# Two edits in an attention and expert kernel: the order of ScalarE's work, and how token weights reach all partitions

## Chip, cores and metric

The kernel runs on one Trainium2 chip, on all 8 NeuronCores, each with its own sequence of 512 tokens and no traffic between cores. The metric is the device time of the slowest core in microseconds (us); lower is better. The median of 3 runs before the change is 299.05 us (298.83 to 300.2).

## What is computed

Four layers, each with a layer norm ahead of it, one behind it and a residual around it, all in float32, for a block of 512 tokens x 128 channels per core:

```python
x = x + ln(attn0(ln(x)))   # 16 heads of 64, 4 key/value heads, rotary, causal
x = x + ln(ffn0(ln(x)))    # shared expert + 8 routed experts, top 2, 128 -> 512 -> 128
x = x + ln(attn1(ln(x)))   # 16 heads of 8, no mask
x = x + ln(ffn1(ln(x)))    # 4 routed experts, top 2, 128 -> 512 -> 128, router with a hidden layer
# of each expert layer:
acc = acc + we[:, None] * ffn(xf, w1, b1, w2, b2)   # we: the token's weight for this expert
```

All tokens go through all experts; `we` is zero for those that were not chosen.

## The kernel before, in words

Everything stays on chip: tokens, weights and activations are in SBUF, products in the 8 banks of PSUM. Each engine has one program written out by hand, and engines meet at semaphores. The stages are a (first attention), b (nine experts: expert 0 is the shared one, with weight 1), c (second attention) and d (four experts). fp32 products are made as three products of rounded parts ("high" and "low"), so each hidden activation is rounded by ScalarE (ACT, L1103, hidh) and its rest is formed by VectorE (DVE, L1395, hidl).

**Stage a.** The work is 24 units: 8 pairs of heads, and for each pair three groups of query blocks (`PIECES`, u = 0, 1, 2), so u0 is one block of 512 keys, u1 two blocks of 384 and 128 keys, u2 one block of 256 keys. Each unit has two heads, s = 0 and 1. A unit goes through five steps: scores (PE, L629), maxima (DVE, L1288), exponentials (ACT, L1038), transposes (PE, L651) with their copy to SBUF (ACT, L1048, tile ptt), product with the values (PE, L664) and its copy (DVE, L1304), product with the output weights (PE, L680), and the sum into yacc (DVE, L1318). PE's turn n is: scores(n+1), output(n-3), values(n-2), transposes(n-1). ACT's turn n is:

```python
if n + 1 < UNITS:
    a_softmax(n + 1)      # both heads
if n >= 1:
    a_transposed(n - 1)   # both heads
```

Transposes and output products share a ring of three PSUM banks, in the order out(n-3, 0), out(n-3, 1), turned(n-1, 0), turned(n-1, 1), so out(n-3, 1) takes the bank of turned(n-2, 0) and has to wait until ACT has copied that one (`ring_free`). values(n-2) waits for both copies of turned(n-2).

**Stages b and d.** PE's order is up(e+2), down(e+1), up(e+3) and so on: up makes the 512 hidden rows of an expert in 4 quarters of 3 products x 512 columns, ACT applies GELU to each quarter (L1099) and rounds pairs of quarters (L1103), DVE forms the rests (`hidden_rest`, L1395), down multiplies back (12 products) into a y bank. DVE's `add_expert` multiplies y by the token weights, tile combb (L1416), and adds it to acc (L1421). combb holds the weight of each token in all 128 partitions, in four slots. The last expert (`last_down`) is cut in halves by columns, and its sum is turned back to tokens on PE (`tokens`, L782), where the norm and the next stage begin.

**Token weights before.** DVE computes the routing (`routing_weights`) and splits the weights in a rounded part and a rest (tile split, 2n columns per block of tokens). PE transposes them (`comb_rows`, L749), ACT copies them (L1109, tile combt, 2n partitions). For each routed expert one PE product with a broadcast column of `pick` spreads the row over 128 partitions (`comb_over`, L761, 512 columns), and DVE (`comb_copy`, L1401) or ACT (L1119 for the last expert of b, L1172 for experts 2 and 3 of d) copies it to combb. There are 8 such products in b and 4 in d. combt is also the stationary operand for the second biases (L797, L798).

**Queues.** SP issues the loads of weights; its last ones before the output are the expert weights of d (f1w), at the end of stage a. DVE's order in b is hidden_rest(e+1, both halves), comb_copy(e+1), add_expert(e). In d it is hidden_rest(2), comb_copy(0), add_expert(0), comb_copy(1), add_expert(1), hidden_rest(3, both halves), add_expert(2), add_expert(3). last_down in d waits for hidden_rest(3, 0).

Of the kernel before, what the change touches and what calls it, by code (L numbers as in the profile page):

```python
# [18 lines left out]
ACT = mybir.ActivationFunctionType  # L19
# [6 lines left out]
P = 128  # L26
# [37 lines left out]
def sandwich_kernel(nc, io):  # L64
    with ExitStack() as ctx:
# [49 lines left out]
        pick0, pick1 = sb("pick0", [2 * N0, N0], F32R), sb("pick1", [2 * E1, E1], F32R)  # L115
# [16 lines left out]
        split = sb("split", [P, NB, 2 * N0], F32R)  # L132
# [40 lines left out]
        combt = sb("combt", [2 * N0, T], F32R)  # L173
# [59 lines left out]
        f_cb_ps, f_cb, f_y, f_read = ({k: sem(f"{n}_{k}") for k in "bd"} for n in ("cbps", "cb", "y", "yread"))  # L233
        f_acc, f_last, f_back = ({k: sem(f"{n}_{k}") for k in "bd"} for n in ("acc", "last", "back"))
        d_rh_ps, d_rh, d_cb = sem("d_rh_ps"), sem("d_rh"), sem("d_cb")
        b_cb = sem("b_cb")
# [29 lines left out]
        def norm_count(which, half):  # L266
# [3 lines left out]
        FFN = {"b": dict(n=N0, routed=E0, first=1, b1=f0b1, rb=r0b, b2h=f0b2h, b2l=f0b2l, pick=pick0,  # L270
                         gelu=ACT.Gelu_apprx_tanh),
               "d": dict(n=E1, routed=E1, first=0, b1=f1b1, rb=r1b2, b2h=f1b2h, b2l=f1b2l, pick=pick1,
# [22 lines left out]
        def y_bank(e):  # L295
            return 4 + e % 2

        def last_bank(k, h):

            e = FFN[k]["n"] - 1  # L300
            return comb_bank(k, e - 1) if h else y_bank(e)

        def comb_bank(k, e):

            return 6 + (e - FFN[k]["first"]) % 2

# [13 lines left out]
        def _(sp):  # L320
# [78 lines left out]
        CONST_PICK = CONST_SEL + 2  # L399

        CONST_ALL = CONST_PICK + 3
# [3 lines left out]
        def _(pool):  # L405
# [133 lines left out]
        def _(pe):  # L539
# [191 lines left out]
            def down(k, e):  # L731

                if e >= 2:
                    pe.wait_ge(f_read[k], e - 1)
# [9 lines left out]
            def comb_rows(k):  # L744

                n = FFN[k]["n"]
                pe.wait_ge(f_split[k], 1)
                for t in range(NB):
                    last = pe.transpose(ps[0:2 * n, LOGIT_BANK[k], t * P:t * P + P],  # L749
                                        split[:, t, 0:2 * n].bitcast(F32), ident[:])  # L750
                last.then_inc(f_ct_ps[k], 1)

            def comb_over(k, e):

                n, m = FFN[k]["n"], e - FFN[k]["first"]
                if m == 0:
                    pe.wait_ge(f_ct[k], 1)
                    pe.wait_ge(const, CONST_PICK)
                if m >= 2:
                    pe.wait_ge(f_cb[k], m - 1)  # L760
# [254 lines left out]
        def _(act):  # L1015
# [14 lines left out]
            def a_softmax(n):  # L1030
# [3 lines left out]
                for s in range(2):  # L1034
# [7 lines left out]
            def a_transposed(n):  # L1042
# [3 lines left out]
                for s in range(2):  # L1046
# [123 lines left out]
            for e in (2, 3):  # L1170
                act.wait_ge(f_cb_ps["d"], e + 1)
                act.activation(combb[:, e % 4, :], ps[:, comb_bank("d", e), :], ACT.Copy).then_inc(d_cb, 1)  # L1172
# [3 lines left out]
        def _(dve):  # L1176
# [182 lines left out]
            def routing_weights(k):  # L1359
# [20 lines left out]
                whole = rt["comb"][:, :, 0:n]  # L1380
                link(dve.tensor_copy(split[:, :, 0:n], whole))
# [16 lines left out]
            def comb_copy(k, e):  # L1398
                m = e - FFN[k]["first"]
                dve.wait_ge(f_cb_ps[k], m + 1)  # L1400
                dve.tensor_copy(combb[:, e % 4, :], ps[:, comb_bank(k, e), :]).then_inc(f_cb[k], 1)  # L1401
                dve.wait_ge(f_cb[k], m + 1)

            def add_expert(k, e):

                dve.wait_ge(f_y[k], e + 1)
# [226 lines left out]
```

## Time and profile before

| | us |
|---|---|
| median of 3 runs | 299.05 |
| the profiled execution, its own time | 298.64 |
| its span, slowest core (core 3) | 296.8 |
| spans of the 8 cores | 295.4 to 296.8 |
| mean granted TensorE clock of the cores | 0.985 to 0.992 |

Stages on the profiled core: a ends at about 113 us with the norm behind it, b at about 178, c at about 253, d at 292. The span runs from the first to the last instruction; the device time has 1.8 us more around it. PE is matrix products, PEld the loads of its stationary operand, DVE VectorE, ACT ScalarE, POOL GpSimd, SPq the DMA issues of SyncE. A bracket at the end of a row of the timeline is the engine's idle time before that row and what ended it. An fp32 product is recorded as two rows, so x8 of L680 are 4 products.

### The profile page before, as it was taken

Reading aid. Unit: us, or ns where it says so; the run is one execution under the profiler, and the core shown is the slowest. Engines: PE = TensorE matmul, PEld = TensorE weight load, DVE = VectorE, ACT = ScalarE, POOL = GpSimd, SP = SyncE. Lnnn points to the kernel's source line nnn. Section 1 sums busy time; section 2 is a strip of 40 time slices with the busy share of each in tenths; the row PEclk is TensorE's granted clock in tenths of the full one; section 3 lists DMA queues with packets and bytes.
Section 4 is the critical chain, followed back from the end, with each engine's and each line's share of the span. In section 5 each row is a group of like instructions: output and inputs, shape, how many; then the busy total and the mean of one; then the engine's idle time right before and its main releaser. Section 6 shows DMA issues by size and latency. Waiting matters only on the chain.

```text
span 296.8 us, 4857 instructions; the slowest of 8 cores (295.4 to 296.8 us)
## 1 busy us (share of the span) xinstructions
PE 270.9 (91%) x1717; PEld 179.4 (60%) x1717; DVE 194.6 (66%) x437; ACT 183.0 (62%) x375; POOL 116.1 (39%) x105
## 2 busy tenths in 40 slices
PE   6897898898898886999999999998999999899993
PEld 2563675676676662877777784454555443398682
DVE  3645556656656638389777667798888842828865
ACT  2257756746756650799667851795676678079740
POOL 4689999999900004110003506994000000413001
PEclk9799999999999997999999999999999999999998
DMA  6435786910000190000000000000000000000001
GB/s 152 149 89 106 198 213 163 250 32 2 0 3 3 41 242 2 0 2 0 1 0 2 0 0 0 3 0 0 0 2 0 0 3 1 0 2 0 0 2 35
DMA packets 10316, 12.63 MB, mean 43 GB/s; under 512 B 2698, under 2 KB 5156, under 8 KB 10292
## 3 DMA queue, kind: packets, MB, share of 16 engines
q1 hardware_dynamic: 10164, 12.12, 15.8%
q8 instruction: 14, 0.23, 0.3%
q0 software_dynamic: 32, 0.07, 0.3%
q10 hardware_dynamic: 96, 0.13, 0.2%
q14 instruction: 10, 0.08, 0.1%
HBM read 9.43 MB, written 0.26 MB: 33 GB/s over the span
## 4 chain that ended last, share of the span: by engine, by line
PE 51%; DVE 6%; ACT 4%; issue 1%; POOL 0%; DVEq 0%
PE ps L562 9%; PE ps L563 8%; PE ps L564 8%; PE ps L889 6%; PE ps L900 5%; PE ps L863 4%; PE ps L551 3%; ACT kst L1134 3%; DVE st L1196 2%; PE ps L761 2%; DVE mv L1201 1%; DVE x L1243 1%; PE ps L875 1%; PE ps L915 1%; DVE mv L1205 1%
## 5 line engine op out<-in xcount | busy, mean ns | idle before, releaser
L419 POOL TENSOR_TENSOR rstd<-mv,neghalf 128x2 f32<-128x2 f32 x16 | 11.5, 720 | 117.6 <-DVE mv L1205 116.8
L1038 ACT ACTIVATE pb<-ps,nm 128x384 f32<-128x384 f32 (+2 forms) x64 | 33.3, 532 | 23.3 <-DVE nm L1288 23.3
L1288 DVE TENSOR_REDUCE nm<-ps 128x2 f32<-128x1024 f32 (+3 forms) x32 | 25.6, 822 | 30.4 <-PE ps L629 30.4
L1395 DVE TENSOR_TENSOR hidl<-hid,hidh 128x1024 fp32r<-128x1024 f32 x26 | 31.5, 1224 | 20.4 <-ACT hidh L1103 20.2
L1158 ACT ACTIVATE pt<-ps 128x512 f32<-128x512 f32 x64 | 34.3, 599 | 15.3 <-PE ps L889 15.1
L1506 DVE TENSOR_REDUCE nm<-ps 128x2 f32<-128x1024 f32 x32 | 38.0, 1219 | 7.3 <-PE ps L863 6.7
L551 PE MATMUL ps<-still 128*128 128x512 bf16 x91 | 27.5, 430 | 5.0 <-DVE mv L1205 3.2
L1048 ACT ACTIVATE ptt<-ps 128x512 f32<-128x512 f32 (+1 forms) x48 | 22.7, 533 | 10.1 <-PE ps L651 10.1
L1099 ACT ACTIVATE hid<-ps,f0b 128x512 f32<-128x512 f32 x36 | 23.3, 682 | 8.8 <-PE ps L564 8.7
L1103 ACT ACTIVATE hidh<-hid 128x1024 fp32r<-128x1024 f32 x26 | 27.6, 1063 | 0.8
L1318 DVE SCALAR_TENSOR_TENSOR yacc<-ps,rsum,yacc 128x128 f32<-128x128 f32 x60 | 18.8, 343 | 10.8 <-issue 4.5
L651 PE MATMUL ps<-ident,pb 128*128 128x128 f32 x160 | 24.7, 283 | 1.3 <-DVE yacc L1318 1.1
L629 PE MATMUL ps<-k,q 64*128 64x512 f32 (+3 forms) x128 | 23.8, 469 | 0.0
L664 PE MATMUL ps<-ptt,v 128*64 128x128 f32 x320 | 22.8, 280 | 0.5 <-ACT ptt L1048 0.5
L889 PE MATMUL ps<-qmt,kst 128*128 128x512 f32 x64 | 22.0, 431 | 0.7 <-ACT pt L1158 0.5
L651 PEld LDWEIGHTS ps<-ident,pb 128*128 128x128 f32 x160 | 16.8, 140 | 7.7 <-issue 5.8
L551 PEld LDWEIGHTS ps<-still 128*128 128x128 bf16 x91 | 8.4, 108 | 20.9 <-issue 8.8
L863 PE MATMUL ps<-kst,qst 128*128 128x512 f32 x64 | 19.8, 418 | 0.1
L664 PEld LDWEIGHTS ps<-ptt,v 128*64 128x64 f32 x320 | 17.0, 136 | 4.1 <-ACT ptt L1048 1.3
L680 PE MATMUL ps<-wo,yt 64*128 64x128 f32 x128 | 12.3, 287 | 7.5 <-ACT ptt L1048 6.6
L889 PEld LDWEIGHTS ps<-qmt,kst 128*128 128x128 f32 x64 | 10.8, 188 | 13.5 <-ACT pt L1158 11.7
L521 POOL MEMSET kst<- 128x8192 f32 x1 | 7.0, 6959 | 30.0 <-PE ps L564 30.0
(254 smaller groups left out, 599.5 us busy)
## 6 DMA issues: line engine op xcount, KB each, us to landing
f0w<-f0w SPq DMA_DIRECT2D x12, 256.0 KB, 4.7
f1w<-f1w SPq DMA_DIRECT2D x8, 256.0 KB, 6.8
q<-oab SPq DMA_DIRECT2D x30, 64.0 KB, 2.5
f0w_late<-f0w SPq DMA_DIRECT2D x6, 256.0 KB, 6.4
k<-oab SPq DMA_DIRECT2D x8, 64.0 KB, 2.0
wo<-wo SPq DMA_DIRECT2D x4, 128.0 KB, 3.4
x<-x SPq DMA_DIRECT2D x2, 128.0 KB, 2.4
wq<-wqa SPq DMA_DIRECT2D x1, 256.0 KB, 4.4
```

Of the source, the lines that this page charges most:

```text
L551: pe.matmul(ps[:, bank, :], still[:, 0:P], still[:], start=True, stop=True)
L562: pe.matmul(out, w_hi, r_hi, start=start, stop=False)
L651: last = pe.transpose(ps[:, ring_bank("turned", n, s), c], pb[:, n % 3, s, c], ident[:])
L664: last = pe.matmul(ps[64 * s:64 * s + 64, 7, P * b:P * b + P], v0[:, kb, D0 * j:D0 * j + D0], ptt[:, n % 3, s, c:c + P], start=(kb == 0), ...
L863: last = pe.matmul(ps[:, 2 * (m % 2) + s, :], qst[:, n, i * P:i * P + P], kst[:, 4 * n + 2 * pair + s, :], start=True, stop=True)
L889: pe.matmul(ps[:, exp_bank(m), :], kst[:, 4 * n + g, kb * P:kb * P + P], qmt[:, n, :], start=True, stop=True).then_inc(c_s2, 1)
L1038: act.activation(pb[:, n % 3, s, c], ps[:, s_bank(n, s), c], ACT.Exp, bias=nm[:, n % 4, k:k + 1], accum_out=sums[:, n % 8, k:k + 1]).then_ ...
L1103: act.activation(hidh[:, e % 2, f - 1:f + 1, :], hid[:, e % 2, f - 1:f + 1, :], ACT.Copy).then_inc(f_hi[k], 1)
L1158: act.activation(pt1[:, m % PRING, :], ps[:, exp_bank(m), :], ACT.Exp, scale=SC1).then_inc(c_exp, 1)
L1288: last = dve.tensor_reduce(nm[:, n % 4, 2 * b:2 * b + 2], ps[:, banks, AT[i]:AT[i] + P * (i + 1)], AX_X, ALU.max, negate=True)
L1395: dve.tensor_tensor(hidl[:, e % 2, two, :], hid[:, e % 2, two, :], hidh[:, e % 2, two, :].bitcast(F32), ALU.subtract).then_inc(f_lo[k], 1)
L1506: dve.tensor_reduce(nm1[:, i, n, 2 * pair:2 * pair + 2], ps[:, 2 * (m % 2):2 * (m % 2) + 2, :], AX_X, ALU.max, negate=True).then_inc(c_nm, 1)
```

## The change

In stage a, ACT takes one head at a time: exponentials(n+1, head 0), copy(n-1, head 0), exponentials(n+1, head 1), copy(n-1, head 1).

In stages b and d the products `comb_over`, the tiles `pick` and the copies of their results are gone. DVE makes one more copy, of the unsplit weights, so split has 3n columns per block of tokens; the transposes take 3n columns; ACT makes a second copy of the transposed rows (combw, 3n partitions), ahead of combt. SP then waits for combw, writes the n whole rows (2 KB each) to a tensor in DRAM, waits until that has landed, and issues one DMA per routed expert that reads its row 128 times, into the 128 partitions of a slot of combb (256 KB). From the fifth on it first waits until the slot is free. add_expert waits for the slot's DMA semaphore. With banks 6 and 7 free of comb_over, y has three banks (4 + e % 3), down waits for f_read one expert later, and the second half of the last expert goes to bank 7.

```diff
-        pick0, pick1 = sb("pick0", [2 * N0, N0], F32R), sb("pick1", [2 * E1, E1], F32R)
-        split = sb("split", [P, NB, 2 * N0], F32R)
+        split = sb("split", [P, NB, 3 * N0], F32R)
-        combt = sb("combt", [2 * N0, T], F32R)
+        combt, combw = sb("combt", [2 * N0, T], F32R), sb("combw", [3 * N0, T])
...
         def y_bank(e):
-            return 4 + e % 2
+            return 4 + e % 3
...
+            return 7 if h else y_bank(FFN[k]["n"] - 1)
...
+            def spread(k):
+
+                n, first = FFN[k]["n"], FFN[k]["first"]
+                sp.wait_ge(f_cw[k], 1)
+                sp.dma_start(rows_out[k][:], combw[2 * n:3 * n, :]).then_inc(f_rows[k], 16)
+                sp.wait_ge(f_rows[k], 16)
+                for e in range(first, n):
+                    if e >= first + 4:
+                        sp.wait_ge(f_read[k], e - 3)
+                    sp.dma_start(combb[:, e % 4, :], rows_out[k][e:e + 1, :].broadcast_to([P, T])
+                                 ).then_inc(f_weights[k][e % 4], 16)
+
+            spread("b")
+            spread("d")
...
             def down(k, e):
-                if e >= 2:
-                    pe.wait_ge(f_read[k], e - 1)
+                if e >= 3:
+                    pe.wait_ge(f_read[k], e - 2)
...
-            def comb_over(k, e):
...
-                pe.matmul(ps[:, comb_bank(k, e), :], FFN[k]["pick"][0:2 * n, e:e + 1].broadcast_to([2 * n, P]),
-                          combt[0:2 * n, :], start=True, stop=True).then_inc(f_cb_ps[k], 1)
...
-                pe.wait_ge(f_read[k], e - 1)
+                pe.wait_ge(f_read[k], e - 2)
                 pe.wait_ge(f_lo[k], 2 * e + 1)
                 part(0, range(NF // 2))
-                pe.wait_ge(f_cb[k] if k == "b" else d_cb, E0 - 1 if k == "b" else 1)
+                pe.wait_ge(f_ct[k], 1)
+                pe.wait_ge(f_cw[k], 1)
                 part(1, range(NF // 2))
...
-            up("b", 3, range(2))
-            comb_over("b", 1)
-            comb_over("b", 2)
-            up("b", 3, range(2, NF))
+            up("b", 3)
             for e in range(2, N0 - 1):
                 down("b", e).then_inc(f_y["b"], 1)
-                comb_over("b", e + 1)
...
-            up("d", 3, range(1))
-            comb_over("d", 0)
-            comb_over("d", 1)
-            up("d", 3, range(1, NF))
-            comb_over("d", 2)
+            up("d", 3)
             down("d", 2).then_inc(f_y["d"], 1)
-            comb_over("d", 3)
             last_down("d")
...
             for n in range(UNITS + 1):
-                if n + 1 < UNITS:
-                    a_softmax(n + 1)
-                if n >= 1:
-                    a_transposed(n - 1)
+                for s in range(2):
+                    if n + 1 < UNITS:
+                        a_softmax(n + 1, (s,))
+                    if n >= 1:
+                        a_transposed(n - 1, (s,))
...
             def comb_rows(k):
                 n = FFN[k]["n"]
                 act.wait_ge(f_ct_ps[k], 1)
+                act.activation(combw[0:3 * n, :], ps[0:3 * n, LOGIT_BANK[k], :], ACT.Copy).then_inc(f_cw[k], 1)
                 act.activation(combt[0:2 * n, :], ps[0:2 * n, LOGIT_BANK[k], :], ACT.Copy).then_inc(f_ct[k], 1)
...
-            act.wait_ge(f_cb_ps["b"], E0)
-            act.activation(combb[:, E0 % 4, :], ps[:, comb_bank("b", E0), :], ACT.Copy).then_inc(b_cb, 1)
...
+                dve.tensor_copy(split[:, :, 2 * n:3 * n].bitcast(F32), whole)
                 link(dve.tensor_copy(split[:, :, 0:n], whole))
...
-            def comb_copy(k, e):
...
-                dve.tensor_copy(combb[:, e % 4, :], ps[:, comb_bank(k, e), :]).then_inc(f_cb[k], 1)
...
             def add_expert(k, e):
                 dve.wait_ge(f_y[k], e + 1)
+                dve.wait_ge(f_weights[k][e % 4], 16 * (1 + (e - FFN[k]["first"]) // 4))
```

## Rows read from the trace of the kernel before

**Rows 1.** The page: busy time of each engine, share of the span.

```profile
PE 270.9 (91%) x1717; PEld 179.4 (60%) x1717; DVE 194.6 (66%) x437; ACT 183.0 (62%) x375; POOL 116.1 (39%) x105
```

**Rows 2.** The page: the chain of waits that ended last, by line.

```profile
PE ps L562 9%; PE ps L563 8%; PE ps L564 8%; PE ps L889 6%; PE ps L900 5%; PE ps L863 4%; PE ps L551 3%; ACT kst L1134 3%; DVE st L1196 2%; PE ps L761 2%; DVE mv L1201 1%; DVE x L1243 1%; PE ps L875 1%; PE ps L915 1%; DVE mv L1205 1%
```

**Rows 3.** PE's waits, 26 to 112 us: us in total, times, longest.

```profile
PE ps L680 <- ACT ptt L1048: 6.6, 10, 0.8
```

**Rows 4.** Timeline of stage a, PE and ACT: start, us, engine, line.

```profile
91.44 0.66 PE L664 MATMUL ps<-ptt,v 128*64 128x128 f32 x8
...
94.44 1.09 PE L664 MATMUL ps<-ptt,v 128*64 128x128 f32 x16
...
99.31 0.58 ACT L1038 ACTIVATE pb<-ps,nm 128x384 f32<-128x384 f32 x1 [1.29 <-DVE nm L1288]
...
101.14 0.67 ACT L1048 ACTIVATE ptt<-ps 128x256 f32<-128x256 f32 x2
...
101.67 0.50 ACT L1038 ACTIVATE pb<-ps,nm 128x256 f32<-128x256 f32 x1
101.67 0.71 PE L680 MATMUL ps<-wo,yt 64*128 64x128 f32 x8 [0.78 <-ACT ptt L1048]
...
102.32 0.66 PE L664 MATMUL ps<-ptt,v 128*64 128x128 f32 x8
...
102.91 1.09 PE L651 MATMUL ps<-ident,pb 128*128 128x128 f32 x8
...
103.66 1.09 ACT L1048 ACTIVATE ptt<-ps 128x512 f32<-128x512 f32 x2 [0.94 <-PE ps L651]
```

**Rows 5.** Timeline of PE in stage b, around spreading products (L761).

```profile
137.08 0.72 PE L761 MATMUL ps<-combt,pick 18*128 18x512 f32 x2
...
141.79 0.39 PE L564 MATMUL ps<-hidh,f0l 128*128 128x512 f32 x1
...
142.53 0.50 PE L562 MATMUL ps<-xth,f0h_late 128*128 128x512 f32 x1
142.87 0.40 PE L563 MATMUL ps<-xtl,f0h_late 128*128 128x512 f32 x1
143.11 0.40 PE L564 MATMUL ps<-xth,f0l 128*128 128x512 f32 x1
```

**Rows 6.** Timeline of stage b: copy of the rows, a DVE sum, down(3).

```profile
135.79 0.59 ACT L1109 ACTIVATE combt<-ps 18x512 fp32r<-18x512 f32 x1
...
139.78 0.69 DVE L1421 TENSOR_TENSOR acc<-acc,weighted 128x512 f32<-128x512 f32 x1
...
145.43 0.39 PE L562 MATMUL ps<-hidh,f0h_late 128*128 128x512 f32 x1
```

**Rows 7.** DMA: issues with KB each and us to landing.

```profile
x<-x SPq DMA_DIRECT2D x2, 128.0 KB, 2.4
...
out<-x SPq DMA_DIRECT2D x2, 128.0 KB, 1.7
...
L388 SPq DMA_DIRECT2D f1w<-f1w x4: 351/429/543, 100.9 to 103.7; - x4
...
DMA to landing us min/median/max: 3.9/6.8/9.2
```

**Rows 8.** Timeline of stage d: ACT, PE, DVE.

```profile
278.20 0.59 ACT L1109 ACTIVATE combt<-ps 8x512 fp32r<-8x512 f32 x1 [0.48 <-PE ps L749]
...
282.17 0.50 PE L562 MATMUL ps<-hidh,f1h 128*128 128x512 f32 x1
...
285.54 0.39 PE L562 MATMUL ps<-hidh,f1h 128*128 128x256 f32 x1
...
283.01 1.23 DVE L1395 TENSOR_TENSOR hidl<-hid,hidh 128x1024 fp32r<-128x1024 f32 x1
```

**Rows 9.** Windows behind stage a: busy time, PEclk is the third column from the end.

```profile
112.50:114.25 1.75, 0.00 (x0) 0.00 (x0) 1.49 (x8) 0.00 (x0) 0.00 (x0) 0.96 0.01 2
114.25:117.50 3.25, 3.12 (x8) 1.16 (x9) 3.20 (x19) 0.00 (x0) 2.06 (x3) 0.50 0.00 0
```

More of the change, by code:

```diff
@@ L232, in sandwich_kernel @@
         f_up, f_gelu, f_hi, f_lo = ({k: sem(f"{n}_{k}") for k in "bd"} for n in ("up", "gelu", "hh", "hl"))
-        f_cb_ps, f_cb, f_y, f_read = ({k: sem(f"{n}_{k}") for k in "bd"} for n in ("cbps", "cb", "y", "yread"))
+        f_y, f_read, f_cw = ({k: sem(f"{n}_{k}") for k in "bd"} for n in ("y", "yread", "combwhole"))
+        f_rows = {k: sem(f"rows_{k}") for k in "bd"}
+        rows_out = {k: nc.dram_tensor("rows_" + k, (n, T), F32, kind="Internal").ap() for k, n in (("b", N0), ("d", E1))}
+        f_weights = {k: [sem(f"weights{slot}_{k}") for slot in range(4)] for k in "bd"}
         f_acc, f_last, f_back = ({k: sem(f"{n}_{k}") for k in "bd"} for n in ("acc", "last", "back"))
-        d_rh_ps, d_rh, d_cb = sem("d_rh_ps"), sem("d_rh"), sem("d_cb")
-        b_cb = sem("b_cb")
+        d_rh_ps, d_rh = sem("d_rh_ps"), sem("d_rh")
         c_qk_ps, c_v_ps, c_v, c_hi, c_lo = (sem(n) for n in ("c_qk_ps", "c_v_ps", "c_v", "c_hi", "c_lo"))
@@ L268, in norm_count @@
             return 2 * NORMS.index(which) + half + 1
-        FFN = {"b": dict(n=N0, routed=E0, first=1, b1=f0b1, rb=r0b, b2h=f0b2h, b2l=f0b2l, pick=pick0,
+        FFN = {"b": dict(n=N0, routed=E0, first=1, b1=f0b1, rb=r0b, b2h=f0b2h, b2l=f0b2l,
                          gelu=ACT.Gelu_apprx_tanh),
-               "d": dict(n=E1, routed=E1, first=0, b1=f1b1, rb=r1b2, b2h=f1b2h, b2l=f1b2l, pick=pick1,
+               "d": dict(n=E1, routed=E1, first=0, b1=f1b1, rb=r1b2, b2h=f1b2h, b2l=f1b2l,
                          gelu=ACT.Gelu)}
@@ L295, in y_bank @@
         def y_bank(e):
-            return 4 + e % 2
+            return 4 + e % 3
         def last_bank(k, h):
[L300 to L305, printed above, removed]
+            return 7 if h else y_bank(FFN[k]["n"] - 1)
         def turned_half(h):
@@ L398, in sandwich_kernel @@
         CONST_SEL = CONST_QUARTER + 1 + 6
-        CONST_PICK = CONST_SEL + 2
-        CONST_ALL = CONST_PICK + 3
+        CONST_ALL = CONST_SEL + 3
         @block.gpsimd
@@ L511, in _ @@
             split_weights(f1b2[:], f1b2h[:], f1b2l[:], b2_split)
-            for pick, n in ((pick0, N0), (pick1, E1)):
-                pool.tensor_tensor(pick[:], ident[0:2 * n, 0:n], ident[0:2 * n, n:2 * n], ALU.add).then_inc(const, 1)
             power("ao")
@@ L748, in comb_rows @@
                 for t in range(NB):
-                    last = pe.transpose(ps[0:2 * n, LOGIT_BANK[k], t * P:t * P + P],
-                                        split[:, t, 0:2 * n].bitcast(F32), ident[:])
+                    last = pe.transpose(ps[0:3 * n, LOGIT_BANK[k], t * P:t * P + P],
+                                        split[:, t, 0:3 * n].bitcast(F32), ident[:])
                 last.then_inc(f_ct_ps[k], 1)
-            def comb_over(k, e):
[L755 to L760, printed above, removed]
-                pe.matmul(ps[:, comb_bank(k, e), :], FFN[k]["pick"][0:2 * n, e:e + 1].broadcast_to([2 * n, P]),
-                          combt[0:2 * n, :], start=True, stop=True).then_inc(f_cb_ps[k], 1)
             def last_down(k):
@@ L1027, in to_channels, with a_softmax @@
                                    ACT.Copy).then_inc(xt_ready[k], 1)
-            def a_softmax(n):
+            def a_softmax(n, tiles=range(2)):
                 act.wait_ge(a_nm, n + 1)
@@ L1033, in a_softmax @@
                     act.wait_ge(a_tr, 2 * (n - 2))
-                for s in range(2):
+                for s in tiles:
                     for b, i in enumerate(PIECES[n % 3]):
@@ L1040, in a_softmax, with a_transposed @@
                                        accum_out=sums[:, n % 8, k:k + 1]).then_inc(a_exp, 1)
-            def a_transposed(n):
+            def a_transposed(n, tiles=range(2)):
                 width = 2 * P if n % 3 == 2 else T
@@ L1045, in a_transposed @@
                     act.wait_ge(a_y_ps, n - 2)
-                for s in range(2):
+                for s in tiles:
                     act.wait_ge(a_tr, 2 * n + s + 1)
@@ L1169, in _ @@
                     comb_rows("d")
-            for e in (2, 3):
-                act.wait_ge(f_cb_ps["d"], e + 1)
-                act.activation(combb[:, e % 4, :], ps[:, comb_bank("d", e), :], ACT.Copy).then_inc(d_cb, 1)
         @block.vector
@@ L1396, in hidden_rest @@
                                   hidh[:, e % 2, two, :].bitcast(F32), ALU.subtract).then_inc(f_lo[k], 1)
-            def comb_copy(k, e):
-                m = e - FFN[k]["first"]
-                dve.wait_ge(f_cb_ps[k], m + 1)
-                dve.tensor_copy(combb[:, e % 4, :], ps[:, comb_bank(k, e), :]).then_inc(f_cb[k], 1)
-                dve.wait_ge(f_cb[k], m + 1)
             def add_expert(k, e):
                 dve.wait_ge(f_y[k], e + 1)
+                dve.wait_ge(f_weights[k][e % 4], 16 * (1 + (e - FFN[k]["first"]) // 4))
                 weights = combb[:, e % 4, :]
@@ L1570, in _ @@
             hidden_rest("d", 2, 1)
-            comb_copy("d", 0)
             add_expert("d", 0)
-            comb_copy("d", 1)
             add_expert("d", 1)
@@ L1576, in _ @@
             hidden_rest("d", 3, 1)
-            for e in (2, 3):
-                dve.wait_ge(d_cb, e - 1)
-                add_expert("d", e)
+            add_expert("d", 2)
+            add_expert("d", 3)
             norm_last(lambda t: ps[:, t, 0:C], f_back["d"])
```

6 lines of the change are left out of this document (removed).

## Prediction

> **What bounds the kernel now.** The first view is the page's busy time [rows 1]: TensorE is busy for 91% of the span, the other engines for 39 to 66%. The second is the chain of waits by line [rows 2]: nearly all of it is PE, with the products of the experts (L562 to L564) and of the second attention (L863, L889, L900) ahead. The spreading products L761 are in the chain too, with 2% of the span. Stage a isn't told apart there, so the third view is what PE waits for between 26 and 112 us [rows 3]: 6.6 us for ACT's copies of the transposed probabilities, in 10 waits of up to 0.8 us. Seven of them are the same place in the loop, once for each pair of heads; the other three are 0.4 us each behind the last scores, where ACT has no exponentials left to reorder. So the change touches work on the path in stages a, b and d, and leaves c as it is.
>
> **Stage a.** The waiting turn stands in [rows 4]. ACT runs four exponentials from 99.31 to 101.14, 0.92 us a head, then two copies until 101.81; PE's output product needs the bank of the first copy and stands for 0.78 us before 101.67; the value product, which needs both copies, starts at 102.32. With the new order the first copy stands ahead of the second head's exponentials, at about 100.2, so the output product no longer waits. But the second copy ends where it ended, at 101.81, since the order doesn't change their sum. With some 0.15 us from a copy's end to PE's start (an estimate, as the first copy ends at about 101.5 and PE starts at 101.67) the value product starts at 101.95 instead of 102.32: 0.37 us are won, not 0.78.
>
> The next turn gives a bit back. ACT's exponentials of head 0 follow at once. The first copy of the next unit can't start before its transposes are done: before, 103.66, which is 1.34 after the value product's start, so now 103.29. Copy, second head's exponential and second copy then take about 0.5 + 0.47 + 0.6 us, until 104.86, and PE can go on at 105.0. PE itself arrives there 3.00 us after the value product of u2 (91.44 to 94.44), at 104.95. So 0.05 is lost, 0.32 stays, and seven times that is **2.2 us**. The ends: nothing, if that second copy is late by 0.3 more, and 5.4 us (7 x 0.78), if the whole wait goes. A loss I exclude, as ACT has gaps in each turn (0.94 and 1.29 us in the brackets). I take 2.2, which is the schedule worked from the rows.
>
> **Stage b, products removed.** From the last product ahead of L761 (141.79) to the first behind it (142.53) are 0.74 us where the plain pitch is 0.23 to 0.24 (142.87 to 143.11), and the first product behind it takes 0.34 to the next instead of 0.23 [rows 5]. Each spreading product so costs 0.62 us, more than its own slot. There are 8: six alone (3.7 us), and one pair (the first of [rows 5]), where the second adds a pitch, 0.85. Sum 4.6 us, all on the path, as PE has no wait in this stage. The end below is 8 x 0.23 = 1.8 (the plain pitch alone), the end above 8 x 0.74 = 5.9.
>
> **Stage b, what is late next.** ACT's copy of the rows (0.59 us, at 135.79 [rows 6]) now comes twice; combw is first and ends at 136.38, and the GELUs of expert 3 start 0.6 later, which PE, four PSUM banks ahead, doesn't notice. A third DVE copy in the split adds 0.2 us ahead of the transposes, which PE reaches later than that anyway. Then two DMAs, one behind the other. No row has a 2 KB row read 128 times. The nearest for the write is the output (128 KB to DRAM, 1.7 us to landing); for the read, the loads of x (128 KB, 2.4) and of f1w (256 KB, 3.9 for the quickest of eight) [rows 7]. I take 1.7 and 3.3, nearer to f1w for the same size on a now empty queue; the ends for both together are 4.1 and 6.3 (2.4 and 3.9). SP has nothing else to do then: f1w is issued by 104 us, and the waits for free slots only order the later ones. So the first weights are there at 136.45 + 5.0 = 141.5. DVE waits for them in add_expert(1), and behind it in its queue stand the rests of expert 3, which down(3) needs. Multiplication and sum take 1.45 (0.69 each [rows 6] and the steps between), the first rest 1.2: 144.2. PE wants it at 145.43 [rows 6] less the three products removed by then (1.47), at 143.96. The cover is all but used up: I count **0.3 us** of wait, ends 0 and 1.6. After that, DVE catches up, because an expert takes PE 5.5 us. Stage b: 4.3 us won.
>
> **Stage d, the same with no cover.** ACT starts the copy at 278.20 [rows 8]; combw is there at 278.8, the row write lands at 280.55, weights 0 at about 283.9, weights 1 about 1.0 later (between the 0.76 that the eight landings of f1w are apart, (9.2 - 3.9) / 7, and that plus an issue of 0.43 [rows 7]). DVE does add_expert(0) and add_expert(1) before hidden_rest(3). Before, it reached that at 283.01 [rows 8]. Now weights 1 are there at 284.9, multiplication and sum end at 286.35, and the first rest at 287.6. last_down can start at 287.65; it started at 285.54 [rows 8]. This contains the four products removed (0.85 + 2 x 0.62 = 2.1): they bring PE to last_down at 283.4, where it now stands still for 4.2 us. Net **2.1 us lost**; with the DMA ends of above 1.2 to 3.4 lost. The sum of the accumulations (f_acc) ends at about 290, before PE comes for it, and costs nothing.
>
> **The clock in that gap.** Behind stage a PE issues nothing from 112.50 to 114.25, after a half-idle stretch; the granted clock falls to 0.50, that is 1.2 of 2.4 GHz, and stays there for 3.25 us of work [rows 9]. A gap of 4.2 us in d is longer, so I expect the same: 3.25 us of products at half the rate give about **1.5 us** more. Ends 0 and 1.7.
>
> **Sum.** -2.2 - 4.3 + 2.1 + 1.5 = -2.9 us against the profiled execution's 298.64 (a span of 296.8 and 1.8 around it), 295.7. That execution is 0.4 below the median of the runs, so against the median: 299.05 - 2.9 = **296.2 us**.
>
> The rows show 1.7 and 3.3 us for the two transfers. The Trainium skill (DMA: Bandwidth & Descriptors, Anatomy of one DMA) gives every DMA a fixed 2.0 us and bytes over 436 GB/s, and this speaks against splitting a job in two dependent ones. As an estimate by that page, 2.0 + 2.6 = 4.6 us instead of 5.0, the total would be 0.6 us lower.
>
> **Rivals.**
> - *The gap in d stays short or the clock stays up.* One of the eight cores did not fall behind stage a, but the slowest core counts. Without the clock term 294.7; with the shortest DMAs too (0.9 in d, 0.3 in b) 293.5. Chance 0.23.
> - *The whole wait in a goes* (7 x 0.78 in place of 2.2): 293.0. The copies' unchanged sum speaks against it. 0.06.
> - *Stage a gives nothing*, since ACT now holds the second head's exponentials back until PE's transposes are done, and that second copy ends later than worked out: 298.4. 0.10.
> - *Slower: the weights come late.* Both stages pay one for one once the cover in b is gone. Two transfers that take 1.4 us longer than my 5.0 eat the gain (2 x 1.4 = 2.8); 2.5 longer give 296.2 + 5.0 = 301.2. All eight cores read one row 128 times at the same moment, which no row here shows; for it speaks f1w's median of 6.8 us [rows 7], against it that this is eight transfers in a queue. 0.15, of which 0.10 over 0.5% slower. The Trainium skill (DMA: Bandwidth & Descriptors, Anatomy of one DMA) says of the wait for a landing: "This can cause a surprisingly long delay especially when the write target is HBM." That is where the rows are written.
> - *It doesn't do what it says*, by a row or slot wait that isn't seen here: around 299 to 302, 0.04.
>
> **How the numbers follow.** A measurement can tell about 0.5%, 1.5 us. My forecast, 0.42, and the first two rivals are faster than 297.55: 0.71. Stage a without gain, and half of the rest, fall within it: 0.17. Slower 0.12. The range leaves out the quickest end of the second rival and late weights beyond 1.7 us: 293.0 to 299.6.
>
> **What would show it.** In the profile after: no L761, and up and down at a pitch of 0.23 throughout (b shorter by 4 to 4.6). PE's wait at L680 gone and replaced by one of 0.4 at L664, once for each pair. DVE's L1416 waiting for a DMA at the first expert of b and d. PE idle for about 4 us ahead of last_down in d, and the granted clock at 0.5 behind it. I'm wrong if the DMAs from combw to landed weights take under 4 or over 6.5 us, if PE has no gap in d, or if the pair's turn in a is shorter by 0.1 or by 0.7.

## The result and the profile after

The changed kernel takes **300.19 us** (median of 20 runs, 298.29 to 302.58), the kernel before on the same chip 298.78 (20 runs, 298.4 to 300.51). The ratio is 1.0041, with a 95% interval of 1.0022 to 1.0059: slower by 0.4%, where 296.2 us and a gain had been forecast, with 299.6 as the upper end. In some executions the chip is in a slower state, in which the cores of one die show a lower granted clock and take over 1% longer (one of the changed kernel's 20, 300.65 us); the ratios leave such executions out.

The profiled execution took 301.47 us. The first view is that of the cores: span and mean granted clock of each.

```profile
core 0: 293.9 us, clock 0.979
core 1: 299.7 us, clock 0.959
core 2: 293.5 us, clock 0.979
core 3: 291.2 us, clock 0.984
...
core 7: 292.7 us, clock 0.979
```

Before, all eight lay between 295.4 and 296.8 us. Now six of them lie between 291.2 and 294.3, under the fastest of before, core 5 with 295.5 is level with it, and core 1 is 2.9 us slower than the slowest before. The time is that of the slowest core, so this one core hides a gain of about 2 us on the others (the middle of the eight is 294.0 against 296.05).

From the page of core 1: its engine totals, the chain that ended last by line, and the issues of the spreading transfers:

```profile
PE 269.5 (90%) x1705; PEld 183.2 (61%) x1705; DVE 187.8 (63%) x430; ACT 181.5 (61%) x374; POOL 116.0 (39%) x103
...
PE ps L568 7%; PE ps L570 7%; PE ps L569 6%; PE ps L881 6%; PE ps L892 5%; PE ps L855 4%; PE ps L557 3%; ACT kst L1120 3%; DMA combb<-rows_d 2%; DMA combb<-rows_b 2%; DVE st L1179 1%; PE ps L777 1%; DVE hidl L1379 1%; DVE x L1226 1%; PE ps L867 1%
...
combb<-rows_b SPq DMA_DIRECT2D x8, 256.0 KB, 4.6
...
combb<-rows_d SPq DMA_DIRECT2D x4, 256.0 KB, 5.5
```

PE has 12 products fewer than in [rows 1], which are the spreading ones, and L761 with its 2% has left the chain [rows 2]. In its place stand two transfers with 2% each: the landings of the weights in b and in d are on the path now.

PE's waits for ACT's copies in stage a, 26 to 112 us (us in total, times, longest). The first line is of the kernel before, beside [rows 3]; the other two are of the changed kernel, where L670 is the old L664 (value product) and L686 the old L680 (output product):

```profile
PE ps L664 <- ACT ptt L1048: 0.5, 1, 0.5
...
PE ps L670 <- ACT ptt L1035: 3.5, 9, 0.5
...
PE ps L686 <- ACT ptt L1035: 1.2, 3, 0.4
```

Of the 7.1 us of before, 6.6 of them in waits of up to 0.8 ahead of the output product, 4.7 us are left. 3.5 of these are now ahead of the value product, with up to 0.5 each; the other 1.2 are three waits of 0.4 ahead of the output product, behind the last scores.

Stages by core, taken from PE's first and last product of each in the timelines (us). The bracketed core of before is its slowest, core 3.

| | before, all cores | after, core 1 | after, other seven |
|---|---|---|---|
| end of stage a | 110.9 to 112.9 (112.49) | 109.67 | 108.1 to 109.5 |
| seam a to b | 6.9 to 7.8 (7.62) | 7.60 | 7.5 to 8.8 |
| stage b | 59.21 to 59.25 (59.22) | 56.65 | 54.88 to 56.49 |
| seam, c, seam | 81.06 to 81.15 (81.13) | 81.09 | 81.07 to 81.13 |
| stage d | 31.21 to 31.23 (31.21) | **39.55** | 34.23 to 35.27 |
| tail | 5.13 to 5.22 (5.13) | 5.14 | 5.14 to 5.22 |

The slowest core against the slowest core: -2.82 - 0.02 - 2.57 - 0.04 + 8.34 + 0.01 = +2.9 us, which is the difference of the spans (299.7 - 296.8). The whole loss is in stage d.

There, on core 1, the timeline of ACT, SP's queue, DVE and PE (start, us, engine, line, and the idle time ahead with what ended it):

```profile
272.74 0.59 ACT L1097 ACTIVATE combw<-ps 12x512 f32<-12x512 f32 x1 [0.49 <-PE ps L755]
...
278.99 0.69 DVE L1395 TENSOR_TENSOR acc<-ps,combb 128x512 f32<-128x512 f32 x1 [5.47 <-DMA combb<-rows_d]
280.67 0.69 DVE L1395 TENSOR_TENSOR weighted<-ps,combb 128x512 f32<-128x512 f32 x1 [0.99 <-DMA combb<-rows_d]
281.39 0.69 DVE L1400 TENSOR_TENSOR acc<-acc,weighted 128x512 f32<-128x512 f32 x1
282.12 2.36 DVE L1379 TENSOR_TENSOR hidl<-hid,hidh 128x1024 fp32r<-128x1024 f32 x2
...
277.77 0.39 PE L570 MATMUL ps<-hidh,f1l 128*128 128x512 f32 x1
283.49 0.55 PE L568 MATMUL ps<-hidh,f1h 128*128 128x256 f32 x1 [5.33 <-DVE hidl L1379]
...
273.36 0.26 SPq L391 DMA_DIRECT2D rows_d<-combw  x1
274.78 1.74 SPq L396 DMA_DIRECT2D combb<-rows_d  x4
```

The copy of the rows ends at 273.33, the write is issued 0.03 later, the first spreading transfer 1.42 after that, and DVE can use weights 0 at 278.99: 5.66 us in all. Then DVE goes the way that was foretold: multiply, 0.99 us for weights 1, multiply, sum, and only then the rest that PE stands waiting for, 5.33 us. The other cores had 4.65 to 5.57 us for the chain and gaps of 3.50 to 4.50.

What came next differs from core to core. Windows of one microsecond, core 1 and then core 2; the first number is the length of the window, the second PE's busy share, and the third from the end the granted clock:

```profile
core 1: us, PE busy (x) PEld busy (x) DVE busy (x) ACT busy (x) POOL busy (x), PEclk, DMA share, GB/s
...
280.00:281.00 1.00, 0.00 (x0) 0.00 (x0) 0.33 (x1) 0.00 (x0) 0.00 (x0) 1.00 1.01 387
281.00:282.00 1.00, 0.00 (x0) 0.00 (x0) 0.97 (x2) 0.00 (x0) 0.00 (x0) 0.95 0.25 94
282.00:283.00 1.00, 0.00 (x0) 0.00 (x0) 0.97 (x2) 0.00 (x0) 0.00 (x0) 0.50 0.00 0
...
284.00:285.00 1.00, 1.00 (x7) 1.00 (x6) 1.00 (x2) 0.00 (x0) 0.00 (x0) 0.50 0.00 0
...
288.00:289.00 1.00, 1.00 (x7) 1.00 (x6) 0.23 (x1) 0.00 (x0) 0.00 (x0) 0.50 0.00 0
...
292.00:293.00 1.00, 1.00 (x6) 1.00 (x6) 0.41 (x2) 0.00 (x0) 0.00 (x0) 0.50 0.00 0
...
294.00:295.00 1.00, 0.56 (x3) 0.26 (x2) 0.70 (x4) 0.00 (x0) 0.39 (x1) 0.50 0.00 0
...
core 2: us, PE busy (x) PEld busy (x) DVE busy (x) ACT busy (x) POOL busy (x), PEclk, DMA share, GB/s
...
280.00:281.00 1.00, 0.26 (x2) 0.29 (x3) 1.00 (x2) 0.00 (x0) 0.00 (x0) 1.00 0.00 0
281.00:282.00 1.00, 1.00 (x8) 1.00 (x8) 1.00 (x2) 0.00 (x0) 0.00 (x0) 0.64 0.00 0
282.00:283.00 1.00, 1.00 (x7) 1.00 (x7) 0.96 (x2) 0.00 (x0) 0.00 (x0) 0.50 0.07 16
...
284.00:285.00 1.00, 1.00 (x7) 0.78 (x6) 0.40 (x1) 0.00 (x0) 0.00 (x0) 0.66 0.00 0
...
286.00:287.00 1.00, 1.00 (x11) 1.00 (x10) 0.42 (x1) 0.00 (x0) 0.00 (x0) 1.00 0.00 0
```

On core 2 the clock falls to 0.50 (1.2 GHz) after PE has resumed, and is back at 1.00 (2.4 GHz) by 286. On core 1 it falls in the gap and stays at 0.50 while PE is busy without a break for eleven microseconds, to the last product: 6 or 7 products to a microsecond instead of 10 or 11.

The same difference between cores stands behind stage a, where the clock falls in both kernels. In the profiled execution of the kernel before, seven cores have the short fall of [rows 9] there and core 7 has none, with the shortest seam a to b (6.9 us). In that of the changed kernel seven cores have the short one, and core 5 this, with the longest seam (8.8 us):

```profile
109.20:116.00 6.80, 5.38 (x13) 1.90 (x14) 5.74 (x29) 0.00 (x0) 3.59 (x6) 0.50 0.00 0
```

### The profile page after: what moved, and what is told of

Its sections match the earlier page's. It is cut to its first block, busy times and chain, and to the rows that moved or that the text cites. A ratio compares the mean times of both kernels' runs of the same rounds, so it can differ in the third digit from the quotient of the medians.

```text
span 299.7 us, 4874 instructions; the slowest of 8 cores (291.2 to 299.7 us)
## 1 busy us (share of the span) xinstructions
PE 269.5 (90%) x1705; PEld 183.2 (61%) x1705; DVE 187.8 (63%) x430; ACT 181.5 (61%) x374; POOL 116.0 (39%) x103
## 4 chain that ended last, share of the span: by engine, by line
PE 45%; DVE 7%; DMA 4%; ACT 4%; issue 1%; POOL 0%; SPq 0%; DVEq 0%
PE ps L568 7%; PE ps L570 7%; PE ps L569 6%; PE ps L881 6%; PE ps L892 5%; PE ps L855 4%; PE ps L557 3%; ACT kst L1120 3%; DMA combb<-rows_d 2%; DMA combb<-rows_b 2%; DVE st L1179 1%; PE ps L777 1%; DVE hidl L1379 1%; DVE x L1226 1%; PE ps L867 1%
## 5 line engine op out<-in xcount | busy, mean ns | idle before, releaser
L1035 ACT ACTIVATE ptt<-ps 128x512 f32<-128x512 f32 (+1 forms) x48 | 25.2, 529 | 10.1 <-PE ps L657 10.0
L670 PE MATMUL ps<-ptt,v 128*64 128x128 f32 x320 | 22.8, 280 | 3.5 <-ACT ptt L1035 3.5
L670 PEld LDWEIGHTS ps<-ptt,v 128*64 128x64 f32 x320 | 17.0, 136 | 7.7 <-ACT ptt L1035 5.8
L881 PEld LDWEIGHTS ps<-qmt,kst 128*128 128x128 f32 x64 | 10.8, 188 | 13.6 <-ACT pt L1144 11.8
L892 PE MATMUL ps<-pt,vs 128*9 128x512 f32 x128 | 16.7, 595 | 0.0
```

Of the source, the lines that this page charges most:

```text
L670: last = pe.matmul(ps[64 * s:64 * s + 64, 7, P * b:P * b + P], v0[:, kb, D0 * j:D0 * j + D0], ptt[:, n % 3, s, c:c + P], start=(kb == 0), ...
L881: pe.matmul(ps[:, exp_bank(m), :], kst[:, 4 * n + g, kb * P:kb * P + P], qmt[:, n, :], start=True, stop=True).then_inc(c_s2, 1)
L892: pe.matmul(ps[32 * g:32 * g + D1 + 1, 7, :], vs[:, kb, 4 * n + g, :], pt1[:, m % PRING, :], start=(kb == 0), stop=(kb == NB - 1), skip_gr ...
```

## The experiments

My theory after the result: stage a and the products removed in b give what they should; the loss is in d, where a gap on PE lets the clock fall, for very different times on the cores. The rivals: the transfers themselves are late in both stages, and the new order in a is worth nothing. In what follows "gap" is PE's idle time ahead of the last expert's down products in d.

**Parts one by one.** e1 has the change's new ACT order alone:

```diff
-                if n + 1 < UNITS:
-                    a_softmax(n + 1)
-                if n >= 1:
-                    a_transposed(n - 1)
+                for s in range(2):
+                    if n + 1 < UNITS:
+                        a_softmax(n + 1, (s,))
+                    if n >= 1:
+                        a_transposed(n - 1, (s,))
```

> The kernel before with ACT's new order in stage a alone; the token weights still go through PE products. My theory (each part has its own price, and the loss lies in stage d): a is shorter by 2.7 us on every core, as the ends of a in the two traces say (110.9 to 112.9 before, 108.1 to 109.7 after), nothing else moves, the cores stay within 1.5 us of each other: 296.1 us, ratio 0.991. Rival (what a wins is given back behind it, by the norm and the clock): 298.8, ratio 1.000.

Measured: 296.56 us, ratio 0.9901 (0.9877 to 0.9925); stage b 59.22 to 59.25 and d 31.21 to 31.24 on all cores. The order is worth 2.8 us against the 299.36 of the kernel before on this chip.

e2 adds the transfers in stage b and keeps the products in d; e3 the other way round. A stage that gets the transfers also gets what comes with them in the change, the removed copies and the third bank for y:

```diff
-            spread("b")
-            spread("d")
+            for k in BY_DMA:      # "b" in e2, "d" in e3; the other stage keeps comb_over and comb_copy
+                spread(k)
```

> The new order in a and the DMAs for the weights of b, stage d with PE products as before. My theory: b is shorter by 2.6 to 4.3 us, by the core's luck with the landings, d takes 31.2 us as before and the clock doesn't fall there: 293.2 us on the slowest core, ratio 0.981, cores 2 to 3 us apart. Rival (the DMAs' varying landings in b are what spreads the cores by 8 us and eats the gain): above 295.5, with the cores over 5 us apart.

> The new order in a and the DMAs for the weights of d, stage b with PE products as before. My theory: d takes 34.2 to 35.3 us instead of 31.2 on most cores and up to 39.5 on one where the granted clock stays at 0.5 until the end: slowest core 296.1 + 3.5 to 8, so 300 to 304 us, median 302, ratio 1.010, cores 4 to 8 us apart. Rival (b is the place of the loss): 296 to 298.

e2: 293.85 us, 0.9811 (0.9784 to 0.9839), stage b 54.88 to 56.72. e3: 302.7 us, 1.0108 (1.0079 to 1.0137). Against e1 the transfers win 2.7 us in b and lose 6.1 in d. So the rival of late transfers in both stages isn't the main cause: the same transfers leave b with a clear gain.

e3's cores show how the loss is made up. Without any gap stage d takes 29.3 us (core 2 below: 32.86 - 3.59 of gap; core 2 of e9: 29.91 - 0.60), against 31.21 with the products, so these cost 1.9 us (an estimate, as no run has d without both). What a core has above 29.3 and its gap is the clock's. For e3's eight cores (gaps 3.59 to 4.41) that is 0.0, 1.4, 1.5, 1.5, 2.2, 4.1, 4.2 and 4.3 us. Core 2's windows are those of the zero:

```profile
280.00:281.00 1.00, 0.47 (x3) 0.05 (x1) 0.69 (x1) 0.59 (x1) 0.00 (x0) 1.00 0.86 277
281.00:282.00 1.00, 0.00 (x0) 0.00 (x0) 0.73 (x2) 0.00 (x0) 0.00 (x0) 1.00 0.71 232
282.00:283.00 1.00, 0.00 (x0) 0.00 (x0) 0.97 (x2) 0.00 (x0) 0.00 (x0) 1.00 0.11 43
284.00:285.00 1.00, 0.94 (x8) 0.97 (x9) 1.00 (x2) 0.00 (x0) 0.00 (x0) 1.00 0.00 0
```

PE stands for 3.59 us and the clock doesn't move.

**The clock alone.** e4 is the changed kernel with 15 idle bf16 products in the gap, which the output doesn't use:

```diff
             down("d", 2).then_inc(f_y["d"], 1)
+            pe.wait_ge(f_ct["d"], 1)
+            pe.wait_ge(f_cw["d"], 1)
+            keep_warm(7, 15)
             last_down("d")
```

> The changed kernel with 15 idle products (bf16, 512 columns, into bank 7) on PE ahead of last_down in d, where it waits 3.5 to 5.3 us for the weights. Theory A (gap and clock, and the clock is what makes one core far slower): the granted clock stays at 1.00 in d on all cores, the wait itself remains, d takes 33 to 34.5 us everywhere; slowest core 4 us quicker than the changed kernel: 296 us, cores within 4 us. Theory B (the late weights alone): no change against the changed kernel, about 300.

Measured: 295.61 us, 0.9873 (0.9847 to 0.9899). The clock is 1.00 in d on all cores and stage d takes 32.71 to 34.87. The transfers and DVE's order are untouched, PE is only kept at work, and 5.0 us come back (against 300.6, which is the changed kernel's ratio of 1.0041 on this chip's 299.36): the clock was the larger part of the loss. Core 7 shows it best, in PE's timeline and one window. Its weights came 6.4 us after the copy, later than on any core of the changed kernel, and its d still takes 34.9 us instead of core 1's 39.55:

```profile
277.43 3.41 PE L557 MATMUL ps<-still 128*128 128x512 bf16 x15
283.19 0.36 PE L568 MATMUL ps<-hidh,f1h 128*128 128x256 f32 x1 [2.34 <-DVE hidl L1382]
...
283.00:284.00 1.00, 0.81 (x7) 0.84 (x8) 1.00 (x2) 0.00 (x0) 0.00 (x0) 1.00 0.00 0
```

**The wait alone.** DVE's order, not the transfer, makes PE wait: add_expert(0) and (1) stand ahead of the rests of expert 3. e5 turns them round in d:

```diff
+            hidden_rest("d", 3, 0)
+            hidden_rest("d", 3, 1)
             add_expert("d", 0)
             add_expert("d", 1)
-            hidden_rest("d", 3, 0)
-            hidden_rest("d", 3, 1)
```

> The changed kernel with one move in DVE's order in d: both rests of expert 3 ahead of add_expert(0), so that they no longer stand behind the wait for the weights. My theory (the DMA itself is harmless, what costs is what is queued behind the wait): PE's gap ahead of last_down falls from 3.5 to 5.3 us to 0.8 to 1.8 (it now waits for the product of expert 0 only, which frees a y bank), the clock stays at 1.00, d takes 29.9 to 30.9 us on every core instead of 31.2 before and 34.2 to 39.5 after: 292.8 us, ratio 0.979. Rival (the 1 MB of reads or the landing itself holds PE up): gap of over 3 us, d over 33 us, 297 us or more.

Measured: 297.22 us, 0.9932 (0.9897 to 0.9967), a miss by 4.4 us. The gap is 2.04 or 2.05 us on every core, and what ends it has changed (PE on core 1):

```profile
279.42 0.39 PE L568 MATMUL ps<-hidh,f1h 128*128 128x256 f32 x1 [2.04 <-DVE acc L1395]
```

PE waits for DVE's read of expert 0's bank, which the last expert writes again; I had not counted that wait (f_read). That read now stands behind both rests, and the second rest needs ACT's last rounding (hidh). And the clock still falls: it costs 1.5 us on six cores, 3.1 on two.

e6 is e2 with the rests of expert 3 ahead of add_expert(1) in stage b, and keeps the products in d. e7 makes both moves in the changed kernel, e5's and this one of b:

```diff
-                if e + 1 < N0:
-                    hidden_rest("b", e + 1, 0)
-                    hidden_rest("b", e + 1, 1)
+                for ahead in {1: (2, 3), 2: ()}.get(e, (e + 1,)):
+                    if ahead < N0:
+                        hidden_rest("b", ahead, 0)
+                        hidden_rest("b", ahead, 1)
```

> The new order in a, DMAs for the weights of b, PE products in d, and in b the rests of expert 3 ahead of add_expert(1). My theory: the gap of 0.4 to 1.8 us that b has at down(3) with the DMAs (and which differs from core to core) goes, so b takes 54.7 to 54.9 us on all cores, the sum of the removed products being 4.4: 291.9 us against 293.85 without the move, cores within 1.5 us. Rival (the later rests then wait on DVE's catching up): b at 56 us, no change against 293.85.

> The changed kernel with both moves of DVE's order. If the theories of the two single moves add up: a 2.7, b 4.4, d 0.3 to 1.3 us shorter than in the kernel before: 291.2 us, ratio 0.974, quicker than both kernels. Rival: if the weights of d still come too late on the slowest core, 293 or more.

e6: **292.63 us**, 0.9768 (0.974 to 0.9796), stage b 54.64 to 54.73 on all cores, spans 287.8 to 289.4: the cores are level again, and the version beats both kernels. DVE in its stage b, core 0:

```profile
138.13 1.23 DVE L1431 TENSOR_TENSOR hidl<-hid,hidh 128x1024 fp32r<-128x1024 f32 x1 [1.02 <-ACT hidh L1134]
139.67 0.69 DVE L1456 TENSOR_TENSOR weighted<-ps,combb 128x512 f32<-128x512 f32 x1 [0.31 <-DMA combb<-rows_b]
```

The rest that PE needs is done before DVE comes to the weights, so a late landing costs DVE 0.31 us and PE nothing. e7: 295.62 us, 0.9874 (0.9848 to 0.99), missed for e5's reason, with gaps of 2.03 to 2.81 in d. Its rival's number came (293 or more), but not for its reason: on the slowest core, 4, DVE doesn't wait for the weights at all, and the clock's fall costs 3.1 us. DVE there:

```profile
277.42 1.23 DVE L1379 TENSOR_TENSOR hidl<-hid,hidh 128x1024 fp32r<-128x1024 f32 x1 [1.02 <-ACT hidh L1091]
278.56 0.68 DVE L1395 TENSOR_TENSOR acc<-ps,combb 128x512 f32<-128x512 f32 x1
```

**The trip through DRAM.** e8 spreads straight from the copy in SBUF, without the write:

```diff
-                sp.dma_start(rows_out[k][:], combw[2 * n:3 * n, :]).then_inc(f_rows[k], 16)
-                sp.wait_ge(f_rows[k], 16)
...
-                    sp.dma_start(combb[:, e % 4, :], rows_out[k][e:e + 1, :].broadcast_to([P, T])
+                    sp.dma_start(combb[:, e % 4, :], combw[2 * n + e:2 * n + e + 1, :].unsqueeze(1).broadcast_to([1, P, T])
```

> The changed kernel with its own order of DVE, but each spreading DMA reads its row from combw in SBUF 128 times, without the trip through DRAM. My theory: the chain to the first weights is shorter by the row write and its landing (1.5 us from issue to issue), so the gap in d is 2.0 to 3.9 us, the clock falls on fewer cores and the time is 296 to 298 us. Rival (reading one partition 128 times is slower than reading DRAM, as all 16 queues meet at one place): landings of over 5 us, gap of over 5 us, 302 us or more.

360.49 us, 1.2044 (1.2013 to 1.2076). The rival holds. The first weights are there 11.3 us after the copy in b and 11.9 us in d on the slowest core, and the second, third and fourth transfer of each stage land there 9.5 to 10.6 us after the one before, so the median of 29.6 us from issue to landing contains the wait for those ahead. The transfers are the chain's largest item:

```profile
DMA combb<-combw 29%; PE ps L879 5%; PE ps L890 4%; PE ps L555 4%; PE ps L853 3%; PE ps L566 2%; PE ps L568 2%; PE ps L567 2%; SPq L394 2%; ACT kst L1118 2%; PE ps L775 2%; DVE st L1177 1%; PE ps L865 1%; PE ps L905 1%; PE ps L986 0%
...
combb<-combw SPq DMA_DIRECT2D x12, 256.0 KB, 29.6
```

**Can the transfers win in d too?** e9 puts the multiply of expert 0 between the two rests (and has e6's order in b); e10 adds 6 idle products:

```diff
+            hidden_rest("d", 3, 0)
             add_expert("d", 0)
+            hidden_rest("d", 3, 1)
             add_expert("d", 1)
-            hidden_rest("d", 3, 0)
-            hidden_rest("d", 3, 1)
...
             down("d", 2).then_inc(f_y["d"], 1)
+            pe.wait_ge(f_ct["d"], 1)      # e10 only, these three
+            pe.wait_ge(f_cw["d"], 1)
+            keep_warm(7, 6)
             last_down("d")
```

> The changed kernel with both rests of an expert's hidden layer ahead of the sums in the first expert stage, and in the last stage the order on VectorE: first rest of expert 3, multiply of expert 0, second rest of expert 3, the other sums. Theory (the gap on TensorE ends when the later of two things is done: the weights of expert 0 have landed and been used, which frees its bank, and the rest is there): the multiply of expert 0 starts about 4.7 us after ScalarE's copy of the rows, some 1.5 us earlier than behind both rests, so the gap ahead of the last expert's down products is 0.6 to 1.7 us against 2.0 to 2.8 us. The last expert stage takes 30.5 us where the clock stays at 1.00 and 32 us where it falls to 0.50, against 31.2 us with the products; all in all 292 us (291 to 294). Rival (the transfers of one core in eight are late, and any gap lets the clock fall): the slowest core keeps a gap of over 2 us and a fall, its stage takes 33 us or more, and the time is 294.5 or more.

> The same kernel with 6 idle products on TensorE ahead of the last expert's down products (about 1.3 us of work at full clock, which the output does not use). Theory (the clock is what is left of the loss): no fall of the clock in the last expert stage on any core, the stage takes 30.3 to 31.3 us on all cores, 291.5 to 292.5 us in all, at or a little under the version with products in the last stage (292.63 on the chip of that run, beside 299.4 before). Rival (the wait, not the clock, is what is left): the gap outlasts the idle products by 0.5 us or more on most cores and the stage takes over 31.5 us, 293 or more.

e9: 293.98 us, 0.9793 (0.9745 to 0.9841). Six cores have gaps of 0.60 to 1.32 and no fall, and take 29.9 to 30.6 us in d, less than with the products. The other two have a fall: core 5 with a gap of 1.87 us (32.6 in d), and core 6, which sets the time, with 2.28 (34.6). So each theory has its part: the median lies at the edge of the first one's range, half a microsecond short of the rival's. DVE and the windows of core 6:

```profile
274.79 1.23 DVE L1379 TENSOR_TENSOR hidl<-hid,hidh 128x1024 fp32r<-128x1024 f32 x1 [2.57 <-ACT hidh L1091]
278.41 0.69 DVE L1395 TENSOR_TENSOR acc<-ps,combb 128x512 f32<-128x512 f32 x1 [2.39 <-DMA combb<-rows_d]
```

```profile
278.00:279.00 1.00, 0.00 (x0) 0.00 (x0) 0.59 (x1) 0.00 (x0) 0.00 (x0) 1.00 0.94 340
...
280.00:281.00 1.00, 1.00 (x10) 1.00 (x9) 0.97 (x3) 0.00 (x0) 0.00 (x0) 0.78 0.08 29
281.00:282.00 1.00, 1.00 (x6) 0.95 (x5) 0.97 (x2) 0.00 (x0) 0.00 (x0) 0.50 0.06 16
...
285.00:286.00 1.00, 1.00 (x7) 1.00 (x6) 0.24 (x1) 0.00 (x0) 0.00 (x0) 0.50 0.00 0
```

Its weights came 6.4 us after the copy (272.05 to 278.41), those of core 2 after 4.7. One late landing among eight cores is enough. With the idle products, e10, it no longer is: 291.77 us, 0.9749 (0.972 to 0.9779), stage d 30.34 to 31.29 on all cores and no fall in it, as its theory had it. (The intervals of e9's and e10's ratios overlap; the difference rests on the stages and clocks of the profiled executions.) PE on core 1, whose weights came 6.0 us after the copy:

```profile
276.54 1.47 PE L557 MATMUL ps<-still 128*128 128x512 bf16 x6
278.64 0.39 PE L568 MATMUL ps<-hidh,f1h 128*128 128x256 f32 x1 [0.64 <-DVE acc L1398]
```

0.64 us of the gap is left and PE goes on at the full pitch (0.12 us between products of 256 columns, where core 1 of the changed kernel shows 0.21). e6 and e10 can't be told apart by their intervals; both are 2.3 to 2.5% faster than the kernel before.

## Why the prediction was wrong

Term by term, forecast against what the runs show (us; for the changed kernel the other seven cores, then core 1):

| term | forecast (ends) | other seven | core 1 |
|---|---|---|---|
| a, new order | -2.2 (-5.4, 0) | -2.8 (e1) | -2.8 |
| b, products removed | -4.6 (-5.9, -1.8) | -4.5 (e6) | -4.5 |
| b, wait for weights | +0.3 (0, 1.6) | 0.2 to 1.8 | 2.0 |
| d, products removed | -2.1 | -1.9 (estimate) | -1.9 |
| d, gap on PE | 4.2 | 3.50 to 4.50 | 5.33 |
| d, clock | +1.5 (0, 1.7) | 1.4 to 1.5 | **4.9** |

- **Stage a** held, in its size and in its shape: the wait left the output product and came back smaller ahead of the value product. It gave 0.6 more than worked out; the waits above account for 2.4 of the 2.8, the rest wasn't traced.
- **The products** held: 4.5 for 4.6, and 1.9 for 2.1. A product that spreads a row costs well over its own slot, as [rows 5] had it. The 4.5 includes what the copies and the third bank for y are worth, which no run tells apart; PE's only wait in b before, 0.3 us at its start, isn't one that they could shorten.
- **The chain of two DMAs** was taken as 5.0 us (ends 4.1 and 6.3). In d it took 4.65 to 5.57 us on seven cores and 5.66 on core 1, 5.1 in the mean: held, and with it the place and the cause of the gap. In b, from the copy's end to DVE's first multiply, it took 4.86 to 6.57 us, 5.9 in the mean, so the wait there was 0.2 to 2.0 us instead of 0.3. Write and wait were shorter than the 1.7 taken (1.40 to 1.43 us in d, on all cores), the read longer than 3.3 (4.21 on core 1). The Trainium skill (DMA: Bandwidth & Descriptors, Anatomy of one DMA) gives about 2.0 us fixed for each, in a fit for DMAs that GpSimd issues, and by it the chain would be an estimated 4.6 us. The quickest core's 4.65 us in d agrees, but the write, which SyncE issues here, would alone be longer than the 1.40 us measured.
- **"The clock in that gap" is the step that failed.** That the clock falls there was right; what it costs was not. I took one fall seen behind stage a, "3.25 us of products at half the rate", and closed the term at 1.7 us. Seven cores of the profiled execution did just that, to a tenth of a microsecond. The eighth stayed at half the clock to the end of its products and lost 4.9. Nothing in the rows excluded this: [rows 9] show one fall of one core, not how long a fall can last. That cores differ stood in the prediction itself, where one of the eight did not fall behind stage a.
- **The sum was made for one typical core.** With the seven cores' terms it comes to between -4.1 and -1.4, and the middle core did win 2.1. But the time is the maximum over eight, and all three uncertain terms (wait in b, gap, clock) differ between cores, where before b and d agreed to 0.04 us. On core 1 the forecast of -2.9 became +2.9: the wait in b gives 1.7 of these 5.8 us, the gap 1.1, the clock 3.4, the products 0.3, and stage a takes 0.6 off (in sum 5.9, by rounding). In 18 of the 19 runs of the changed kernel that its ratio takes in, at least one core has a mean clock of 0.967 or less, where in the profiled one the cores with the short fall in d have 0.979 to 0.984; in the next run four cores reach 298.8 to 299.7 us. The mean doesn't tell where a fall was, but by it nearly every run has some core with a longer one, and my range held none of it.
- **The rival that ended slower** saw part of it: on core 1 the weights were 1.6 us late in b and 0.7 in d, which is 2.8 of the miss by the terms above. But late weights alone had to eat the gain, with 1.4 us in both stages, and e2 wins 2.7 us over e1 with such transfers in b. The rest is that the gap takes the clock along, and e4, which keeps the waits for the weights and loses the fall, is faster than the kernel before.
- I also missed that the last expert's bank waits for DVE's read of expert 0. It cost nothing in the changed kernel, but it made e5 and e7 miss.

What stays open is what decides between no fall, a short one and a long one. A gap of 3.59 us left the clock at 1.00 (e3, core 2) and gaps of 2.04 let it fall for 1.5 or 3.1 us of loss (e5), so the gap's length alone doesn't. Nor does it decide whether the clock falls before or after PE resumes: in e3 core 1's fell 1.0 us after and cost 4.1 us, core 3's 1.9 us before and cost 2.2 us.

## What to carry to other kernels

In a program whose time is that of the slowest of several cores, a wait on a DMA turns one stage length into eight different ones; forecast the worst core, and give the terms that vary an end taken from the worst case that the mechanism allows, not from the one instance in the trace. Work on an engine's path can be worth keeping where its replacement leaves a gap that lets the clock fall: replace it where other work covers the wait (stage b, -4.5 us), and in the stage without cover keep it, or fill the gap. When a producer's result is late, look at what its consumer's queue does first: moving two subtractions ahead of the late data levelled the eight cores in b.

## What the runs showed of the hardware

- **A fall of the clock has no fixed length.** The loss beyond the gap was 0, 1.4 to 1.5, 2.2, 3.1, or 4.1 to 4.9 us for the same work on different cores. On core 1 of the changed kernel the clock stayed at 0.50 through eleven microseconds of unbroken products. The Trainium skill (TensorE: Matmul & The Clock Gate, Part 1: The HAM clock gate) says that "the default state is throttled, and activity releases the throttle". Core 2 agrees, back at 1.00 by 286 us; core 1, as busy, was not released in this trace, and the measurement decides. Its products show the half rate too: 0.21 us apart, where core 1 of e10 has 0.12.
- **The fall can come after the gap.** In e5 on core 1 PE resumes at 279.42 and the clock is at 0.88 in that microsecond, 0.50 in the next two. With idle products in the gap no core fell in d in the profiles of e4 and e10.
- **A row read 128 times is slow from SBUF and not from DRAM.** From one partition the first 256 KB landed 11.1 to 11.8 us after its issue, and the next ones queued behind it, up to 33.8 us (e8, about 27 GB/s on the page; core 0's DMA engines were busy for 0.94 of the time from 138 to 140 us and moved 29 GB/s). From DRAM each landed in 3.0 to 5.8 us (changed kernel, all cores), with all eight cores reading at about the same time.
- **A small dependent write is cheap.** From the issue of the 8 KB write to DRAM in d to the issue of the transfer that waits for it: 1.40 to 1.43 us on all eight cores; in b, with 18 KB, 1.45 to 1.48.
